# Cross-attention of a perceiver block on one core: the batch loop of four engines written out as straight code

**Trace summary.** One profiled execution on the slowest core, in us unless ns is written; L12 is line 12 of the kernel. 1 busy time (PEld: TensorE's weight loads), 2 busy tenths in 40 slices (PEclk: granted clock), 3 DMA queues, 4 the chain that ended last, 5 costly groups with the idle time before them and its releaser, 6 DMA issues. The chain is left out here.

```text
span 3434.5 us, 68244 instructions
## 1 busy us (share of the span) xinstructions
PE 3120.0 (91%) x25686; PEld 2788.1 (81%) x25686; DVE 1999.4 (58%) x3501; ACT 1595.7 (46%) x3187; POOL 191.5 (6%) x102
## 2 busy tenths in 40 slices
PE   6899999999999999999999999999689499868886
PEld 5799888889888988888898888899547399858886
DVE  5455655555565555556555555655424788657774
ACT  3355555555555554555455455555412600045563
POOL 0000000000000000000000000000040400122222
PEclk9899999999999999999999999999899555768897
DMA  7311211121121121112112211211260000066663
GB/s 300 112 37 49 71 55 43 60 61 46 45 74 48 43 74 48 49 43 76 52 37 71 62 43 44 71 37 37 53 144 1 16 1 0 1 212 211 210 209 108
DMA packets 233795, 253.60 MB, mean 74 GB/s; under 512 B 21256, under 2 KB 168872, under 8 KB 233024
## 3 DMA queue, kind: packets, MB, share of 16 engines
q1 hardware_dynamic: 231968, 241.79, 22.6%
q0 software_dynamic: 1280, 4.20, 0.4%
q10 hardware_dynamic: 288, 4.19, 0.3%
HBM read 215.42 MB, written 34.70 MB: 73 GB/s over the span
## 5 line engine op out<-in xcount | busy, mean ns | idle before, releaser
L210 PE MATMUL fills<-wv_group,ctxT_hi 128*128 128x256 f32 x4096 | 804.3, 290 | 1.1 <-DVE ctxT_lo L414 0.6
L218 PE MATMUL fills<-ctxT_hi,wk_pairs 128*128 128x512 f32 x2048 | 694.2, 400 | 1.1 <-DVE keys L429 0.7
L210 PEld LDWEIGHTS fills<-wv_group,ctxT_hi 128*128 128x128 f32 x4096 | 663.9, 194 | 10.2 <-DVE ctxT_lo L414 7.1
L429 DVE SCALAR_TENSOR_TENSOR keys<-fills,bk,keys 64x512 fp32r<-64x512 f32 x512 | 383.5, 749 | 414.5 <-ACT keys L345 410.8
L210 PE MATMUL fills<-wv_group,ctxT_lo 128*128 128x256 f32 x2048 | 584.1, 285 | 0.0
L345 ACT ACTIVATE keys<-fills,bk 64x512 fp32r<-64x512 f32 x512 | 350.5, 684 | 418.2 <-PE fills L218 414.9
L218 PEld LDWEIGHTS fills<-ctxT_hi,wk_pairs 128*128 128x128 f32 x2048 | 386.5, 189 | 80.6 <-DVE ctxT_lo L414 2.1
L422 DVE TENSOR_TENSOR values<-fills,values 128x512 fp32r<-128x512 f32 x256 | 177.1, 692 | 446.0 <-ACT values L340 446.0
L466 DVE TENSOR_TENSOR probsT<-probsT_ps,probsT 128x512 fp32r<-128x512 f32 x504 | 348.6, 692 | 104.0 <-ACT probsT L377 94.2
L218 PE MATMUL fills<-ctxT_lo,wk_pairs 128*128 128x512 f32 x1024 | 401.0, 392 | 0.0
L210 PEld LDWEIGHTS fills<-wv_group,ctxT_lo 128*128 128x128 f32 x2048 | 397.6, 194 | 1.9
(11 more groups left out here) (231 smaller groups left out, 3825.5 us busy)
## 6 DMA issues: line engine op xcount, KB each, us to landing
e_raw<-in_L_ffn_W SPq DMA_DIRECT2D x64, 1024.0 KB, 5.2
ctx_stage<-in_ctx SPq DMA_DIRECT2D x128, 256.0 KB, 2.8
wv_group<-wv_split SPq DMA_DIRECT2D x64, 512.0 KB
wk_pairs<-wk_split SPq DMA_DIRECT2D x128, 256.0 KB, 3.2
q<-q_split SPq DMA_DIRECT2D x256, 64.0 KB, 2.6
q_split<-p_qb SPq DMA_DIRECT2D x16, 512.0 KB, 3.7
o_parts<-o_half SPq DMA_DIRECT2D x128, 64.0 KB, 1.6
a_ua<-o_parts SPq DMA_DIRECT2D x32, 256.0 KB, 7.7
```

The source lines that it names most:

```text
L210: last = nc.tensor.matmul(pJ[:, bank[0], 256 * k:256 * k + 256], c[:, t, s:s + P], wv[:, w, t, :], start=t + n == 0, stop=t == DT - 1 and ...
L218: last = nc.tensor.matmul(pJ[:, bank[0], :], wk[:, p, w, t, :], c[:, t, 512 * j:512 * j + 512], start=t + n == 0, stop=t == DT - 1 and n == 2)
L429: last = nc.vector.scalar_tensor_tensor(out=keys[DK:P, x, 512 * j:512 * j + 512], in0=pJ[DK * a:DK * a + DK, bk_, :], scalar=bk_sb[:, 4 * ...
```

**Timings so far.**

| what | value |
|---|---|
| median of 3 runs | 3434.3 us (3432.89 to 3434.44) |
| span of the profiled execution | 3434.5 us (first to last instruction; the page gives no other time of it) |
| PE busy | 3120.0 us, 91% |
| PE weight loads busy | 2788.1 us, 81% |
| DVE busy | 1999.4 us, 58% |
| ACT busy | 1595.7 us, 46% |
| POOL busy | 191.5 us, 6% |

**Computes.**

```
x = x + xattn(layernorm(x), ctx, ctx)      # cross-attention: 16 heads of 64, 8 batches
x = x + attn(layernorm(x))                 # self-attention with 20 rounds of row and column normalising
x = x + ffn(layernorm(x))                  # 8 experts, top-1 routing

# xattn, B=8, T=128 queries, S=2048 context rows, D=512
q = (query @ Wq + bq) / 8
k = ctx @ Wk + bk
v = ctx @ Wv + bv
out = softmax(q k^T) v @ Wo + bo           # per head
```

**Patch.** On SP, PE, ACT and DVE the register loop over batches 0 to 6 is replaced by a loop of the program that writes the kernel, so that the seven batches stand one behind the other as code and `b` is a constant in all of them. Nothing else changes. The same four lines go on each engine; line numbers behind them fall by one to four (L257 becomes L256, for example).

```diff
@@ cross_attention, block.tensor (sync, scalar and vector alike)
-            if batches > 1:
-                with pe.Fori(0, batches - 1) as b:
-                    batch(b, False)
+            for b in range(batches - 1):
+                batch(b, False)
             batch(batches - 1, True)
```

More of the change, by code:

```diff
@@ L184, in _ @@
             wk_load(sp, 1, 1)
-            if batches > 1:
-                with sp.Fori(0, batches - 1) as b:
-                    batch(b, False)
+            for b in range(batches - 1):
+                batch(b, False)
             batch(batches - 1, True)
@@ L404, in _ @@
                         exp(0, 0, c)
-            if batches > 1:
-                with act.Fori(0, batches - 1) as b:
-                    batch(b, False)
+            for b in range(batches - 1):
+                batch(b, False)
             batch(batches - 1, True)
@@ L492, in _ @@
                 fill_lo_vk(ST + m, m % 2, 0, m // 4, m % 4)
-            if batches > 1:
-                with dve.Fori(0, batches - 1) as b:
-                    batch(b, False)
+            for b in range(batches - 1):
+                batch(b, False)
             batch(batches - 1, True)
```

**Forecast.** PE was taken to bound the kernel, busy 91% of the span, so its pauses and slow clock count. 3434.5 - 48.1 - 6.7 + 3.1 = 3382.8 us, 3382.6 against the median; range 3373 to 3393.

**After the run.** Run time went down by 1.5%.

The changed kernel takes 3380.97 us (median of 4 runs, 3377.07 to 3385.79), the kernel before 3433.6 us (3428.17 to 3434.44); the ratio is 0.9852, 95% interval 0.9839 to 0.9864. The profiled execution took 3385.79 us and has a span of 3384.1 us, 50.4 us less than that of before.

The account below looks back on a forecast made before the run.

Parts of the forecast that it names:

- The joins, -48.1 us: From a batch's last `weigh` to the next one's piece 1: six joins lose PE's pauses (36.7 us) and lower clock (11.4).
- rival (b): At the joins: only the branch's pause goes, the second pause belongs to the code's place and stays; 3406 us, chance 0.04.
- Three of the four edits are costed at nothing: PE's matmuls cover them.: At the joins, the edits of SP, ACT and DVE gain nothing; without cover they would cost a few us a join.
- The register instructions, -6.7 us: PE's register instructions with waits at first `weigh` of a head go: six a batch, 0.16 us each, bounds 5.3 to 7.3.
- The clock from piece 47 on, +3.1 us: Pieces 47 to 63: PE's clock falls after a context-block pause in four of seven batches, not two, 1.55 us each.
- a few us either way: Stages after the batches: their many short pauses meet the clock at other moments, of the size of one or two dips.
- (a): Context blocks: the clock dips after both pauses in every batch, 14 dips, 18.6 us back; 3398 us, chance 0.06.
- (c): Batch starts: something unnamed makes the pauses, they stay, and only the 6.7 us of register work go; 3427.6 us, chance 0.02.
- (d): PE's straight code arrives late and pauses PE, 110 packets in seven batches; 3713 us at 3 us each, chance 0.03.

Follow-up runs that it names:

- one_pass: Kernel before with PE's loop written as seven loops of one pass each, SP, ACT and DVE straight: 3379.6 us, ratio 0.9862.
- peel: Kernel before with PE's batch 0 straight ahead of its loop over batches 1 to 6, the other engines straight: 3421.2 us, ratio 0.9978.
- shift64: Kernel before, all loops kept, PE's first context block turned nine times, so 64 more instructions stand ahead of PE's loop: 3408.9 us, ratio 0.9942.
- shift128: Kernel before, all loops kept, PE's first context block turned 17 times, so 128 more instructions stand ahead of PE's loop: 3414.6 us, ratio 0.9955.
- pe_only: Kernel before with the batches straight on PE alone, the loop kept on SP, ACT and DVE: 3401.4 us, ratio 0.9922.
- pe_act_dve: Kernel before with the batches straight on PE, ACT and DVE, the loop kept on SP: 3378.9 us, ratio 0.9852.
- pe_act: Kernel before with the batches straight on PE and ACT, the loop kept on SP and DVE: 3397.4 us, ratio 0.9913.
- others_only: Kernel before with the batches straight on SP, ACT and DVE, the loop kept on PE: 3431.4 us, ratio 1.0011.
- pe_dve: Kernel before with the batches straight on PE and DVE, the loop kept on SP and ACT: 3388.2 us, ratio 0.9882.

**Why the prediction was right, and where not.**

**The joins, -48.1 us.** Right in size and cause: 76.87 us for the six became 28.86, which is -48.0. Two pauses and the lower clock behind them went together. The cause is settled as far as this case can: a branch that falls through costs nothing (one_pass), a branch back that draws no code costs 0.2 us (self-attention), one whose target has to be brought makes PE pause until 1.2 to 1.6 us behind the end of the packet, and a second block is due when the top stands just ahead of a block's end (peel, shift64, shift128). What rival (b) said, that the second pause belongs to the place in the code, is true of its cause; but it takes the jump too, for straight code crosses the same block ends without a pause. One reading of the term was too narrow: it had the clock fall after two stops of 3 us. It also fell behind a single one at all six joins of shift128 and behind single waits of 2.2 us in pe_only.

**"Three of the four edits are costed at nothing: PE's matmuls cover them."** This step failed, though the sum didn't. What covered ACT's and DVE's branches was PE's pauses, which the change takes away. Costed one by one, PE's edit gives 28 us, and ACT's and DVE's the other 22, given PE's. I read "waits for PE" in the earlier trace rows as a lack of cost. It only said that PE was later. The sentence after it, that without cover they would cost a few us a join, is what pe_only measured: 2.0 us in the join and 1.5 to 2.3 of lower clock behind it. Since the change straightens all four engines together, the failed reason cost the forecast nothing: that is luck, and of PE's edit alone the same sum would have been 20 us wrong. SP's at nothing was right, with 0.3 us behind its branch.

**The register instructions, -6.7 us.** Measured by windows: pieces 1 to 46 of batches 1 to 6 took 1162.8 us before and 1158.0 after, -4.8; batch 0 adds -0.8, an estimate from the others (its other -1.5 is no part of this: before, its piece 1 ran at a granted clock of 0.76 and took 7.19 us, now it took 5.64 at 1.00). From piece 47 to 63 the stretch without a clock fall went from 81.07 or so to 80.97, -0.1 a batch and not -0.16, since the context blocks wait 0.1 us longer each. About -6.2 in all, inside the bounds of 5.3 to 7.3.

**The clock from piece 47 on, +3.1 us.** Three batches of seven against two, +1.6 us, where I took four. The eleven profiles of the changed kernels have 0 to 4 of them. The change and pe_act_dve have them in the same batches (1, 4 and 6), so they are not mere chance of one execution, but what picks the batches was not found.

**Rivals.** (a) wanted 14 such falls, and three came. (c) is ruled out by the change itself, whose batches all start without a pause. (d), code that arrives late, didn't come: the seven batches drew 105 packets of PE's code, and no pause with the releaser "issue" is left there.

**What the sum left out.** From piece 0 of batch 7 to the end the changed kernel takes 3.3 us longer (1214.9 against 1211.6). I had said a few us either way. Two of them have a place, the loop of 19 passes in self-attention. The rows of one of its operands, first and last start, before and after:

```profile
L1218 PE MATMUL c_pV<-c_cp,c_atp x3648: 165/166/187, 2748.2 to 2941.1; 128*128 128x3 bf16 x192
```

```profile
L1214 PE MATMUL c_pV<-c_cp,c_atp x3648: 164/166/187, 2694.9 to 2889.8; 128*128 128x3 bf16 x192
```

192.9 us have become 194.9. All twelve profiles divide by one thing: the five with DVE's batch loop kept (before, pe_only, pe_act, shift64, shift128) have 192.6 to 192.9 us, the seven with DVE straight have 194.9 to 195.3. The list of DVE's waits in that loop shows where it is lost, before (2762 to 2946 us) and after (2709 to 2895 us):

```profile
DVE c_tot L1247 <- issue: 3.6, 18, 0.2
```

```profile
DVE c_tot L1243 <- issue: 5.9, 18, 0.4
```

They are the 18 branches back of DVE's own loop. From the branch to DVE's next instruction it is 0.19 us on average in the five profiles and 0.31 in the seven. That is 2.2 us for 18, and it would account for others_only being 2 us slower than before. Why a branch of the same loop takes longer there, perhaps by the place at which the loop's code now stands, was not tried and stays open.

In the span: -48.0 (joins), -6.2 (register work), +1.6 (clock from piece 47), -1.5 (slow stretch of batch 0), +0.5 (start), +3.3 (behind batch 7) make -50.3, against -50.4 measured.

The sum had -51.7. So its terms were right or nearly so, and that the total came so close is in part luck: 0.5 us less saved on the registers and 1.5 less lost to the clock from piece 47 on stand beside -1.5, +0.5 and +3.3 that were in no term. It also took the span of before and its median for one number. But a span is about 1.7 us shorter than the time of its execution (3384.1 and 3385.79 of the change), so the profiled execution of before, with a span of 3434.5, was likely 2 to 3 us slower than its median, and that of the change was 4.8 us slower than its own.

**What to carry to other kernels.**

A register loop whose body has to be loaded anew each pass pays for each branch back, on PE 3 to 7 us of pauses here, and 8 on average with the lower clock behind two of them. The loop's row of code packets shows it beforehand: 123 in seven batches here, none in the self-attention loop, whose branches took 0.2 us. And when the last pass of a loop runs into straight code, that join shows in the old trace what the others would take. Where several engines loop together, the one with the longest pause hides the others' pauses: change all that the bound engine waits for, or most of the gain goes into the next wait. If the loop must stay, where its top stands matters: half of PE's pauses here went away with 64 more instructions ahead of it.

**What the runs showed of the hardware that was not expected.**

- The second pause: PE ran 3 instructions of the loop's body, then paused again for 2.7 to 3.4 us; with 5 instructions' shift it ran 8 and paused for 2.2 us at the first join, and with 64 or 128 more instructions ahead the second pause was gone.
- The same loop of DVE, the same instructions: 0.19 us from a branch back to the next instruction in the five kernels that keep DVE's batch loop, 0.31 in the seven that don't.
- PE's clock behind a stop: behind the waits of 1.7 us in pe_dve it never fell in the 193 us that followed (six joins); behind those of about 2.2 us in pe_only it fell six times in six; behind one of about 3 us once in six in shift64 and six times in six in shift128; and behind those of 1.67 us at the context blocks now and then, 0 to 4 times in a profile. The length of a stop alone doesn't decide.
